# A graph-attention layer with a top-1 expert feed forward: a register load placed behind the weighings, rows normalised after their gather, early gathers, bias waits at first use

## What was changed

In the edge loop the stage `blocks` moves from in front of `accumulate([0])` to right behind `weigh([2])`; three counted waits and the semaphore increments beside them go. `rows_d` gets 260 words a row instead of 513: the row, then its scale `rs`, its shift `nmr`, the probability and a zero. The 49 ScalarE normalisations of the closing block and the seven stores of normalised rows go, one store of the four extra words a row comes. ScalarE normalises the gathered rows in the feed forward instead, four tiles an item between the fifth and the sixth ReLU of the item before. Two of the 64 row gathers are issued at the end of the closing block, as soon as `ti` and the stores are done. In the routing the order of the first operations changes, the counting matmuls become bf16, three reductions become one, and one of the two map products moves to ScalarE. The waits for `b1` and `b2` stand at their first use.

```diff
-    XR = 2 * D + 1
+    XR = D + 4
 ... # weigh, edge loop
                                 if isinstance(t, int) and t == 0:
                                     dve.wait_ge(s_bias, 32)
-                                own(dve, gate_dve)
+                                    own(dve, gate_dve)
 ... # accumulate, edge loop
                             if u == 0:
                                 dve.wait_ge(d_sc, t + 1)
-                            wait_for(dve, d_acc, UN * t + u)
-                            own(dve, gate_dve)
+                            else:
+                                dve.wait_ge(d_acc, UN * t + u)
                             dve.wait_ge(p_agg, NQ * t + (u + 1) * NQ // UN)
...
-                    (2, weigh([0])), (3, accumulate([2])), (2, weigh([1])), (2, weigh([2])), (1, presence), (2, zeroed), (2, rescale),
+                    (2, weigh([0])), (3, accumulate([2])), (2, weigh([1])), (2, weigh([2])), (1, blocks), (1, presence), (2, zeroed), (2, rescale),
...
-                    (1, node_max_part(3)), (0, last_max_part(0)), (1, blocks), (2, accumulate([0])), (0, last_max_part(1)),
+                    (1, node_max_part(3)), (0, last_max_part(0)), (2, accumulate([0])), (0, last_max_part(1)),
...
+        MT = CH // P
+        EARLY = MT // 2
+        xnb = [acc[:, oe + i * MT * D:oe + (i + 1) * MT * D].rearrange("p (m d) -> p m d", m=MT) for i in range(2)]
...
-                sp.wait_ge(v_prb, 1)
-                for t0 in range(0, NB, GT):
-                    t1 = min(NB, t0 + GT)
-                    sp.wait_ge(w_n, t1)
-                    sp.dma_start(rows_d[t0 * P:t1 * P, D:XR].rearrange("(t p) d -> p t d", p=P),
-                                 xn1[:, t0:t1, :]).then_inc(s_xst, 16)
-                    stores += 1
-                sp.wait_ge(s_xst, 16 * stores)
+                sp.wait_ge(v_prb, 4)
+                sp.dma_start(rows_d[:, D:XR].rearrange("(t p) c -> p t c", p=P), extra[:, :, :]).then_inc(s_xst, 16)
+                sp.wait_ge(s_xst, 16 * NSTORE)
...
+                pool.wait_ge(v_ti, 1)
+                pool.wait_ge(s_xst, 16 * NSTORE)
+                for m in range(EARLY):
+                    pool.indirect_dma_start(xe[0][:, m, :], None, rows_d, bass.IndirectOffsetOnAxis(ti[:, m:m + 1], 0),
+                                            bounds_check=NB * P - 1, oob_is_err=False).then_inc(s_xe00, 16)
...
-                for t in range(NORM_FIRST):
-                    norm_x1(t)
                 act.wait_ge(v_dl, 1)
                 act.activation(pe_, dl, ACT.Exp).then_inc(a_p, 1)
-                for t in range(NORM_FIRST, NB):
-                    norm_x1(t)
+                for h in range(2):
+                    t0, t1 = h * MH, min(NB, (h + 1) * MH)
+                    act.wait_ge(v_hi, 2 * h + 1)
+                    act.activation(mvt[:, t0:t1, 1, :], oh_hi[:, t0:t1, :], ACT.Copy, scale=pcol[:, 0:1]).then_inc(a_mv, 1)
...
-                pe.matmul(bank[4][:, 0:NE], tri[:, :], first.rearrange("p t e -> p (t e)"), start=True, stop=True)
-                pe.matmul(bank[5][:, 0:NE], ones[:, :], first.rearrange("p t e -> p (t e)"), start=True,
+                pe.matmul(bank[4][:, 0:NE], tri_b, first_b.rearrange("p t e -> p (t e)"), start=True, stop=True)
+                pe.matmul(bank[5][:, 0:NE], ones_b, first_b.rearrange("p t e -> p (t e)"), start=True,
...
-                chained(dve.tensor_tensor(L, L, over_t(gb), ALU.add))
+                chained(dve.tensor_tensor(tot, tot, over_t(gb), ALU.add))
+                dve.wait_ge(w_l, NG)
...
+                dve.tensor_copy(extra[:, :, 0], rs[:, :]).then_inc(v_prb, 1)
+                dve.tensor_copy(extra[:, :, 1], nmr[:, :]).then_inc(v_prb, 1)
+                dve.memset(extra[:, :, 3], 0.0).then_inc(v_prb, 1)
...
-                chained(dve.tensor_tensor(fp, pos, first, ALU.mult), False)
-                chained(dve.tensor_tensor(fe, first, e8[:, :].unsqueeze(1).to_broadcast([P, NB, NX]), ALU.mult))
-                chained(dve.tensor_reduce(posf[:, :], fp, AX_X, ALU.add), False)
-                chained(dve.tensor_reduce(ef[:, :], fe, AX_X, ALU.add), False)
-                chained(dve.tensor_reduce(fsum[:, :], first, AX_X, ALU.add))
-                chained(dve.scalar_tensor_tensor(kept[:, :], posf[:, :], float(CAP), fsum[:, :], ALU.is_lt, ALU.mult), False)
-                chained(dve.scalar_tensor_tensor(slot[:, :], ef[:, :], float(SL), posf[:, :], ALU.mult, ALU.add))
-
-                chained(dve.scalar_tensor_tensor(sfar[:, :], slot[:, :], -float(FAR), kept[:, :], ALU.add, ALU.mult))
+                chained(dve.scalar_tensor_tensor(kept, pos, float(CAP), first_b, ALU.is_lt, ALU.mult), False)
+                chained(dve.tensor_tensor(spot, pos, e8[:, :].unsqueeze(1).to_broadcast([P, NB, NX]), ALU.add))
+                chained(dve.tensor_tensor(spot, spot, kept, ALU.mult))
+                chained(dve.tensor_reduce(sfar[:, :], spot, AX_X, ALU.add))
...
-                    chained(dve.tensor_scalar(mvt[:, t0:t1, 1, :], oh_hi[:, t0:t1, :], pcol[:, 0:1], None, ALU.mult))
...
-                    for m in range(MT):
+                    for m in range(EARLY if isinstance(t, int) and t == 0 else 0, MT):
                         pool.indirect_dma_start(xe[r][:, m, :], None, rows_d, bass.IndirectOffsetOnAxis(ti[:, MT * t + m:MT * t + m + 1], 0),
...
-                    pe.wait_ge(s_xe[r], 16 * MT * (n + 1))
                     for half in range(2):
+                        pe.wait_ge(k_x, 2 * t + half + 1)
...
-                                                  xe[r][:, c, D + k * P:D + (k + 1) * P], ident[:, :])
+                                                  xnb[r % 2][:, c, k * P:(k + 1) * P], ident[:, :])
...
-                act.wait_ge(s_b, 32)
...
+                def norm(t, r, n):
+                    wait_for(act, m_t, t - 1)
+                    for m in range(MT):
+                        if m % (MT // 2) == 0:
+                            arrived(act, t, r, n, m)
+                            own(act, gate_act)
+                        o = act.activation(xnb[r % 2][:, m, :], xe[r][:, m, 0:D], ACT.Identity, scale=xe[r][:, m, D:D + 1],
+                                           bias=xe[r][:, m, D + 1:D + 2])
+                        if m % (MT // 2) == MT // 2 - 1:
+                            o.then_inc(k_x, 1)
...
+                RF = FC // 2 + 1
+                slots(act, NI, 4, [(1, relu(range(RF))), (0, norm), (1, relu(range(RF, FC)))])
```

More of the change, by code:

```diff
@@ L1062, in _ @@
                     (0, one_hot(0)), (0, one_hot(1)), (0, shift_bias),
-                    (2, weigh([0])), (3, accumulate([2])), (2, weigh([1])), (2, weigh([2])), (1, presence), (2, zeroed), (2, rescale),
+                    (2, weigh([0])), (3, accumulate([2])), (2, weigh([1])), (2, weigh([2])), (1, blocks), (1, presence), (2, zeroed), (2, rescale),
                     (1, candidates), (0, scan), (1, of_superstep), (1, with_adst), (0, last_marks), (1, leaky), (1, running), (1, final),
                     (1, before), (1, node_max_part(0)), (1, change), (1, node_max_part(1)), (1, node_max_part(2)), (0, last_max),
-                    (1, node_max_part(3)), (0, last_max_part(0)), (1, blocks), (2, accumulate([0])), (0, last_max_part(1)),
+                    (1, node_max_part(3)), (0, last_max_part(0)), (2, accumulate([0])), (0, last_max_part(1)),
                     (2, accumulate([1])), (0, last_max_part(2)), (0, last_max_part(3))])
         ti = tabs[:, 0:NT]
+        CH = SL // 2
+        MT = CH // P
+        FETCH = 3
+        EARLY = MT // 2
+        oe = KD * F + FC * D
+        xe = [acc[:, oe + i * MT * XR:oe + (i + 1) * MT * XR].rearrange("p (m d) -> p m d", m=MT) for i in range(4)]
+        oe += 4 * MT * XR
+        xnb = [acc[:, oe + i * MT * D:oe + (i + 1) * MT * D].rearrange("p (m d) -> p m d", m=MT) for i in range(2)]
+        assert oe + 2 * MT * D <= NB * ROW
+        s_xe = [sem(f"s_xe{i}") for i in range(4)]
+        s_xe00 = sem("s_xe00")
         w1f = sb("w1f", [P, KD, F])
@@ L1102, in build @@
             xl = Gf[:, 0:NB * D].rearrange("p (t d) -> p t d", d=D)
-            xn1 = Gf[:, 0:NB * (D + 1)].rearrange("p (t d) -> p t d", d=D + 1)
+            extra = Gf[:, 0:NB * 4].rearrange("p (t c) -> p t c", c=4)
             lns, lnb = (ohTf[:, 2048 + i * D:2048 + (i + 1) * D] for i in range(2))
@@ L1111, in build @@
             L, dl, pe_, eq, used, first, tot, inc = (small(i) for i in range(8))
-            pos, fp, fe = (xf3[:, i * 512:i * 512 + NE].rearrange("p (t e) -> p t e", e=NX) for i in range(3))
+            pos, kept, spot = (xf3[:, i * 512:i * 512 + NE].rearrange("p (t e) -> p t e", e=NX) for i in range(3))
             o = 3 * 512
@@ L1119, in build @@
             o += NB * NT
-            assert o <= NB * D and NT == P // 2 and NB * (D + 1) <= PH * NJ * ROW
+            assert o <= NB * D and NT == P // 2
             lo_i = srcs[:, 2 * NT + P + 9 * NB:2 * NT + P + 10 * NB]
```

(111 more changed lines are left out.)

9 lines of the change are left out of this document (removed).

## What the kernel has to compute

```python
x = x + gat(layernorm(x), src, dst)      # N = 6250 nodes, D = 256, 100000 edges sorted by dst
x = x + moe(layernorm(x))                # 8 experts, width F = 1024

def gat(x, src, dst):                    # 8 heads of 32 channels
    h = (x @ W).reshape(N, 8, 32)
    alpha = leaky_relu(a_src[src] + a_dst[dst], 0.2)
    ex = exp(alpha - segment_max(alpha, dst)[dst])
    attn = ex / (segment_sum(ex, dst)[dst] + 1e-16)
    out = segment_sum(h[src] * attn[:, :, None], dst) + bias + x
    out = elu(out)
    return (out - mean) * rsqrt(var + 1e-5) * ln_scale + ln_bias

def moe(x):                              # x is the normalised row
    probs = softmax(x @ gate_w + gate_b)
    idx, prb = argmax(probs), max(probs)
    pos = running count of each token in its expert    # cumsum of the one-hot
    kept = pos < C                                     # C = ceil(1.25 * N / 8) = 977
    buf[idx, pos] = x  (kept tokens)
    y = relu(buf @ w1 + b1) @ w2 + b2
    return nan_to_num(y[idx, pos] * prb * kept)
```

## The kernel as it stood

| what | value |
|---|---|
| time, median of 3 (range) | 1833.92 us (1832.22 to 1835.08) |
| profiled execution: its own time, its span | 1832.18 us, 1830.5 us |
| busy, share of the span: PE, DVE, ACT, POOL | 77%, 70%, 52%, 50% |
| stretch 118 to 1185 us, busy: PE, DVE, ACT, POOL | 781.0, 860.6, 720.7, 726.9 us |
| stretch 1340 to 1400 us, busy: PE, DVE, ACT, POOL | 38.8, 19.8, 5.5, 12.1 us |
| stretch 1400 to 1800 us, busy: PE, DVE, ACT, POOL | 398.9, 187.9, 77.4, 115.9 us |
| weighings (L1030, 3 a batch) started in 250 to 400, 400 to 550, 850 to 1000 us | 36, 36, 36 |
| idle time of VectorE before L1053 that nothing in the profile ends, 118 to 1185 us | 110.4 us, 151 times |
| packets of the hardware DMA queue q1 | 89276, 12.7% of 16 engines' span |

### Its profile

The page is one execution under the profiler, slowest core; times in us unless marked ns, Lnnn a source line. Parts: engine busy times, 40 slices in busy tenths (PEclk is TensorE's granted clock), DMA queues, the critical chain, the costliest instruction groups (busy, mean ns, idle before and its releaser), DMA issues. The chain is left out here.

```text
span 1830.5 us, 43417 instructions
## 1 busy us (share of the span) xinstructions
PE 1411.0 (77%) x11515; PEld 1045.2 (57%) x11515; DVE 1277.4 (70%) x4196; ACT 951.4 (52%) x2663; POOL 924.2 (50%) x992
## 2 busy tenths in 40 slices
PE   5735777777777777777777777768729999999997
PEld 4524655655655555555555555527626676666765
DVE  6545888888878887888878888699643544544534
ACT  4565777676666766677666767336622112112121
POOL 0175777777777777677767772070022323223211
PEclk9958999999999999999999999886559999999999
DMA  6353444444443343334334342243587333224300
GB/s 217 106 149 89 110 110 108 108 109 109 107 111 103 104 107 101 102 104 109 102 97 108 102 104 48 82 148 70 119 179 233 108 87 111 74 65 110 86 3 7
DMA packets 136386, 192.53 MB, mean 105 GB/s; under 512 B 53461, under 2 KB 103488, under 8 KB 136124
## 3 DMA queue, kind: packets, MB, share of 16 engines
q0 software_dynamic: 46400, 128.83, 26.3%
q1 hardware_dynamic: 89276, 62.03, 12.7%
q10 hardware_dynamic: 576, 0.39, 0.1%
HBM read 164.75 MB, written 35.61 MB: 109 GB/s over the span
## 5 line engine op out<-in xcount | busy, mean ns | idle before, releaser
L663 POOL DMA_INDIRECT G<-table,srcs x784 | 749.0, 955 | 284.3 <-issue 207.5
L814 PE MATMUL bank<-x_sb,oh 128*128 128x264 f32 x1968 | 516.5, 408 | 111.5 <-DVE acc L1053 65.5
L814 PEld LDWEIGHTS bank<-x_sb,oh 128*128 128x128 f32 x1968 | 365.9, 196 | 197.6 <-issue 136.4
L1030 DVE TENSOR_TENSOR x_sb<-G,bank 128x1024 f32<-128x1024 f32 x246 | 291.9, 1214 | 12.3 <-issue 5.0
L1633 ACT ACTIVATE G<-bank,b1s 128x465 f32<-128x465 f32 (+1 forms) x128 | 85.5, 668 | 383.3 <-PE bank L1606 383.3
L725 ACT ACTIVATE dist<-iota_n,drel 128x128 bf16<-128x128 f32 x820 | 248.8, 397 | 0.0
L1574 POOL DMA_INDIRECT out<-ohT,tabs x64 | 67.4, 1053 | 284.2 <-DVE ohT L1686 272.0
L1053 DVE TENSOR_TENSOR acc<-acc,bank 128x264 f32 x246 | 104.9, 426 | 124.7 <-issue 110.4
L1566 POOL DMA_INDIRECT acc<-rows_d,tabs x64 | 64.8, 1012 | 184.5 <-POOLq L1075 132.1
L693 ACT ACTIVATE bank<-a 128x96 f32<-128x96 f32 x82 | 20.8, 254 | 248.2 <-DVE a L911 239.0
L1651 DVE COPY oh<-bank 128x512 f32<-128x512 f32 x32 | 20.7, 686 | 164.7 <-PE bank L1596 164.6
(11 more groups left out here) (263 smaller groups left out, 2414.0 us busy)
## 6 DMA issues: line engine op xcount, KB each, us to landing
G<-table,srcs POOLq DMA_INDIRECT x784
acc<-in_L_ffn_w SPq DMA_DIRECT2D x8, 1024.0 KB, 7.6
table<-hrow SPq DMA_DIRECT2D x49, 132.0 KB, 1.7
rows_d<-G SPq DMA_DIRECT2D x7, 899.5 KB, 12.6
out<-rows_d SPq DMA_DIRECT2D x1, 6250.0 KB
rows_d<-acc SPq DMA_DIRECT2D x6, 1024.0 KB, 8.4
G<-in_x SPq DMA_DIRECT2D x3, 1664.0 KB, 17.4
w1f<-in_L_ffn_w SPq DMA_DIRECT2D x4, 1024.0 KB, 5.3
```

Source lines behind the costliest of these rows:

```text
L663: pool.indirect_dma_start(Gf2[:, o:o + ROW], None, table, bass.IndirectOffsetOnAxis(srcs[:, w * SUB + j:w * SUB + j + 1], 0)).then_inc(s_g ...
L814: mm = pe.matmul(bAG[(r + u) % 2][:, 0:ROW], oh[:, r % 2, j, :], W[:, j * ROW:(j + 1) * ROW], start=(s == 0), stop=(s == SUB - 1))
L1030: dve.tensor_tensor(W4[:, u * SUB:(u + 1) * SUB].rearrange("p s h g -> p (s h) g")[:, :, 0:HC], g, e.unsqueeze(2).to_broadcast([P, SUB * H ...
```

## Measured

The kernel now needs 2.6% less time.

The changed kernel took 1785.37 us (median of 4 runs, 1782.89 to 1786.84) against 1833.07 us before, a ratio of 0.9739 with a 95% interval of 0.9721 to 0.9757. 47.7 us went; 59 were forecast (45 in the edge loop, 14 behind it), and 1785 lies in the range of 1758 to 1800 us.

A forecast was written before the change was run, and what follows sets the result against it. VectorE was taken to bound the edge loop, with GpSimd's gathers the bound after the change, and TensorE the feed forward. 1833.9 less 45 (loop) and 14 (behind it) gave 1775 us, range 1758 to 1800 us.

The forecast's parts named there:

- 45 in the edge loop: Edge loop: gathers end 30 us sooner and the drain shrinks from 60 to about 45 us; gain 45 us.
- 14 behind it: Closing block and hand-over: routing loses about 5 us, the 18 us between lists and first matmul lose 9; gain 14 us.
- the hand-over to the feed forward: Finished lists to first matmul: without stores of normalised rows and with early halves, 9 of 18 us go.
- the idle 1.27 us in front of the accumulation: VectorE, edge loop: the gap is the register load; behind a weighing of about 1.2 us, about 1.1 us a batch go.
- GpSimd would become the bound: Edge loop: 784 gathers at 0.948 us and 0.30 us of issue need 978 us of 1028, capping the gain.
- 90 us: Edge loop: about 1.1 us a batch off VectorE's path over 82 batches; not all of it can be had.
- the end of the gathers: Edge loop, GpSimd: gathers end 30 us sooner, as some 15 us of the 50 are the start.
- The drain behind them: After the last gather: the drain, 60 us of a full ring, shrinks to about 45 us.
- The routing: Closing block: loses about 5 us of chained operations and float32 counting matmuls.
- The store of small packets: Closing block: 6,272 packets at about 42 ns over 16 engines take about 16 us, hidden under the routing.
- the normalisations fit beside the ReLUs: Feed forward: stays bound by TensorE (398.9 of 400 us); ScalarE has room for four normalisations an item.
- The way to slower: Load stays exposed, transposes wait about 2.2 us in each of 16 items: near 1862 us; slower by over 0.2%: chance 0.04.

## Looking back

### Why the prediction was right, and where its sizes were off

The main cause: before the change VectorE set the pace of the edge loop at about 12.7 us a batch, with 1.2 us of it spent on work of its instruction stream that counts as busy on no engine, namely a load of six registers (0.88 us) and a wait with four semaphore increments (0.36 us). The change takes both off its path: the load still takes 0.81 us in the trace, but 99% of it lies beside VectorE's other work instead of 17%, and the wait and the increments are gone. That was worth 101.7 us in kernels with a quarter of the gathers left out; in the real one GpSimd's 784 gathers, 1.26 us each without a pause, became the bound and left 39.3 us. Behind the loop 8.1 us more went, in the closing block and the hand-over to the feed forward. A start that happened to be 2.3 us later took some of it back: the two traced executions lie 45.4 us apart, the medians 47.7.

- That the idle 1.27 us in front of the accumulation was the register load, and that it hides behind a weighing of 1.2 us: right. With the load put back alone the gap was there again at 1.15 us and the kernel took 0.9791 of the time before; with the load moved alone it took 0.9773. The load's size was a little off: 0.88 us a batch instead of 1.1, since not the whole gap was the load. The pace it was set against, 12.5 us a batch, was 12.7 over 750 us. The Trainium skill, in "Runtime: NRT & Kernel Launch", section "Instruction fetch mechanics", gives about 200 ns a register for the register loads that the runtime puts in. For six registers that would be an estimate of 1.2 us; the load in this kernel is one of its own, from a table in SBUF, and its 0.81 us in the trace lie below that.
- The prediction gave the removed wait and increments nothing. With the load left in its old place their removal, with the rest of the change, shortened the loop by 24.8 us; where the gathers were thinned out, so that VectorE set the pace, it was worth 29.7 us. In the sum this missing term changed little, since the load alone already brought VectorE down to GpSimd's pace: with the load moved alone the loop took 1045.7 us, with the whole change 1049.8 us.
- That GpSimd would become the bound and cap the gain: right, and it is the step that kept the forecast from 90 us. The term that came out short is the end of the gathers, forecast 30 us sooner; from first to last they gained 22.0 us, as each took 957 ns instead of 948 (784 times 9 ns is 7 us). The drain behind them was forecast at 45 us and took 43.5.
- The routing was forecast to lose 5 us, and the stretch that holds it, from the loop's end to the finished lists, lost 5.3; which of the edits in it gave this was not tried. The store of small packets, for which an estimate of 16 us stood, landed 9.3 us after its issue, long before the lists.
- The step that failed was the hand-over to the feed forward: 9 of 18 us were forecast from the missing stores and the early gathers, 2.8 came. (With the load moved alone the old hand-over took 21.0 us instead of 18.0, so the 2.8 us are uncertain by about as much.) The missing stores did bring the first gather 6.7 us nearer to the lists. But two gathers at the end of one block keep the next block from starting: the third gather came 2.87 us behind the second, where 0.30 us is usual. The rows of the second half then landed while the 1 MB bias load of the new block kept the DMA engines 84 to 100% busy. With all four gathers in the new block the stretch took 12.5 us instead of 15.2. The normalisation, too, stands between landing and transposes now, 1.1 us for half an item.
- That the normalisations fit beside the ReLUs: right. The feed forward took 463.2 us from its first matmul, 463.4 before. The way to slower, a load still exposed in its new place and transposes that wait for the normalisations in every item, did not come about.

### What to carry to other kernels

Idle time of an engine that ends by "issue" can be work of its instruction stream: register loads, waits and semaphore increments cost time that no busy share shows. Here a load issued behind a long operation of the same engine ran beside it, and the increments could be left out. The instructions of a queue can be read one by one in the source view. Before costing such a gain, work out the pace of the next engine, here the count of gathers times busy plus issue time, since gains of the same engine do not add up beyond it. Work sent ahead of a block's end delays that end; if the rest of it has to wait for the next block, sending it ahead can cost more than it gives.

### What the runs showed of the hardware that was not expected

The gather took 948 ns (median) in the kernel before and with the load moved alone, but 957 ns in all five kernels run with the new closing block and feed forward beside the changed kernel itself, though its own code is the same; why was not tried. A load of six registers from SBUF took VectorE's queue 0.81 us (median), 0.14 us a register. A wait and four increments, four instructions in the trace, cost VectorE's stream 0.36 us, about 90 ns for each instruction, though their median in the trace is 21 ns. And TensorE's granted clock in 250 to 1000 us was 0.97 of full speed before and 0.93 after, when it had more to do but waited for gathered rows, up to 4.6 us at a time; it was 0.99 where fewer gathers let VectorE set the pace again. Between its two levels of 1.2 and 2.4 GHz it thus spent more time at the lower one after the change, though TensorE was not the bound; whether the waits are the cause was not tried by itself.
